# Graph attention on eight cores: the late adjacency codes made by GpSimd

## The edit

GpSimd makes the codes n = 16 to 31, in order, after the last part of `fold` and each as its tile has landed; they count on a semaphore of their own, `late_coded`, on which SyncE's loads from n = 22 on and VectorE's masks of the second half wait. VectorE's codes 16 to 31 are gone.

```diff
+        late_coded = sem("late_coded")
...
-                if n >= ARING:
+                if n >= NJ + ARING:
+                    sp.wait_ge(late_coded, n - ARING - NJ + 1)
+                elif n >= ARING:
                     sp.wait_ge(adj_coded, n - ARING + 1)
...
+            pool.wait_ge(fold_split, 6)
+            for n in range(NJ, 2 * NJ):
+                pool.wait_ge(adj_loaded[n % ARING], 16 * (n // ARING + 1))
+                pool.tensor_scalar(adj_code[:, 1, n - NJ, :], adj_in[:, n % ARING, :], 0.0, float(EDGE),
+                                   ALU.is_gt, ALU.mult).then_inc(late_coded, 1)
             norm_rstd(0, 0, NI)
...
-                dve.wait_ge(adj_coded, NJ * half + CJ * (c + 1))
+                if half:
+                    dve.wait_ge(late_coded, CJ * (c + 1))
+                else:
+                    dve.wait_ge(adj_coded, CJ * (c + 1))
...
-            def coded_by(m):
-
-                c = min(max(m - NCH * (H - 1) + 1, 0), 7)
-                return NJ + (0, 3, 6, 8, 10, 12, 14, NJ)[c]
...
-                for n in range(coded_by(m - 1), coded_by(m)):
-                    code(n)
-
```

## The program it belongs to

```python
Wh = (X @ W).reshape(B, N, H, F)                      # 2048 x 256, 4 heads of 64
e_src = einsum('bnhf,hf->bnh', Wh, a_src); e_dst = einsum('bjhf,hf->bjh', Wh, a_dst)
e = leaky_relu(e_src[:, :, None, :] + e_dst[:, None, :, :], 0.2)
e = where(adj > 0, e, -1e9)
alpha = softmax(e, axis=2)
out = layernorm(x + elu(einsum('bijh,bjhf->bihf', alpha, Wh)))
```

## Baseline

| | before |
|---|---|
| time, median of 3 runs | 214.43 us (213.75 to 215.03) |
| the profiled execution's own time | 215.12 us |
| its span, slowest core | 213.3 us (cores 200.7 to 213.3) |
| TensorE busy | 171.9 us |
| VectorE busy | 156.4 us |
| ScalarE busy | 148.6 us |
| GpSimd busy | 38.1 us |
| `adj_code` on VectorE | 32 instructions, 22.5 us |
| `adj_in` loads | 32 of 512 KB, median 10.9 us from issue to landing |

### One profiled run, no edit

How to read it: one execution, slowest core, us unless ns; L and a number is a source line. 1 busy time by engine, 2 the same in 40 slices (tenths; PEclk the granted TensorE clock), 3 DMA queues, 4 the chain that set the end, 5 groups by cost and what they waited for, 6 DMA issues and landing times.

```text
span 213.3 us, 9283 instructions; the slowest of 8 cores (200.7 to 213.3 us)
## 1 busy us (share of the span) xinstructions
PE 171.9 (81%) x4278; PEld 165.6 (78%) x4278; DVE 156.4 (73%) x273; ACT 148.6 (70%) x182; POOL 38.1 (18%) x38
## 2 busy tenths in 40 slices
PE   7049789667953799999948659999999999999900
PEld 2059779667952699999938659999999999999900
DVE  0031279996999999399999940499899798298770
ACT  2062738992999999999995992039979989710033
POOL 3053666480049200000000000000050000000110
PEclk9857976999999579999995996999999999999985
DMA  2799939998899920000399960020002400000005
GB/s 64 71 287 323 354 114 198 238 289 332 211 228 346 327 91 3 3 3 6 64 237 323 314 250 6 12 94 3 6 3 78 129 3 3 3 6 5 3 0 197
DMA packets 11622, 27.88 MB, mean 131 GB/s; under 512 B 896, under 2 KB 5568, under 8 KB 11584
## 3 DMA queue, kind: packets, MB, share of 16 engines
q1 hardware_dynamic: 11584, 27.30, 43.3%
HBM read 25.17 MB, written 2.13 MB: 128 GB/s over the span
## 4 chain that ended last, share of the span: by engine, by line
PE 60%; DMA 12%; DVE 8%; issue 6%; SPq 5%; POOL 4%; ACT 3%; ACTq 0%
PE banks L1068 56%; DMA adj_in<-adjT 12%; DVE adj_code L606 2%; SPq L313 2%; SPq L335 2%; PE banks L1029 2%; ACT xT_sb L591 1%; ACT sign L501 1%; PE banks L1018 1%; DVE pos L635 1%; PE banks L1045 1%; POOL fold_part L457 1%; POOL fold_part L447 1%; POOL fold_part L460 1%; DVE val_rows L669 1%
## 5 line engine op out<-in xcount | busy, mean ns | idle before, releaser
L1068 PE MATMUL banks<-val_rows,pos 128*128 128x65 f16 x2048 | 111.8, 197 | 15.0 <-issue 10.4
L501 ACT ACTIVATE sign<-s_bc,big_d 128x1024 int8<-128x1024 f32 x113 | 119.0, 1136 | 0.0
L1068 PE MATMUL banks<-val_rows,neg 128*128 128x65 f16 x2048 | 110.8, 197 | 0.0
L1068 PEld LDWEIGHTS banks<-val_rows,pos 128*128 128x128 fp8e4 x2048 | 86.6, 100 | 15.8 <-issue 13.8
L1068 PEld LDWEIGHTS banks<-val_rows,neg 128*128 128x128 fp8e4 x2048 | 85.9, 100 | 0.9 <-issue 0.9
L635 DVE TENSOR_TENSOR pos<-sign,adj_code 128x1024 int32<-128x1024 int32 x32 | 41.4, 1293 | 3.7 <-ACT sign L501 2.0
L606 DVE TENSOR_SCALAR adj_code<-adj_in 128x1024 uint8<-128x1024 int32 x32 | 22.5, 743 | 13.4 <-DMA adj_in<-adjT 13.3
L411 POOL TENSOR_TENSOR rstd<-var_eps,minus_half 128x8 f32<-128x8 f32 (+3 forms) x4 | 5.1, 1270 | 132.5 <-DVE var_eps L825 132.5
L641 DVE TENSOR_SCALAR neg<-pos 128x1024 int32<-128x1024 int32 x32 | 23.5, 736 | 0.3
L521 ACT ACTIVATE expo<-head 128x512 f32<-128x512 f32 x7 | 4.4, 629 | 23.0 <-DVE head L699 23.0
L678 DVE TENSOR_TENSOR row<-banks,lift 128x520 f32<-128x520 f32 x7 | 4.9, 699 | 18.4 <-PE banks L1068 18.3
(11 more groups left out here) (94 smaller groups left out, 124.1 us busy)
## 6 DMA issues: line engine op xcount, KB each, us to landing
adj_in<-adjT SPq DMA_DIRECT2D x32, 512.0 KB, 10.9
s_bc<-s_rows SPq DMA_DIRECT2D x7, 512.0 KB, 9.0
xT_sb<-xT SPq DMA_DIRECT2D x4, 512.0 KB, 12.3
xT_sb<-x SPq DMA_DIRECT2D x2, 1024.0 KB, 13.0
out<-xT_sb SPq DMA_DIRECT2D x4, 256.0 KB, 2.6
out<-xT_sb SPq DMA_DIRECT2D x1, 512.0 KB, 3.0
out<-xT_sb SPq DMA_DIRECT2D x1, 384.0 KB, 2.6
w_aug<-w SPq DMA_DIRECT2D x1, 256.0 KB, 3.0
```

The lines of the kernel that those rows point to most:

```text
L501: a = act.activation(sign[:, m % SRING, i, :].bitcast(I8), s_bc[:, u % SBR, :], ACT.Identity, bias=big_d[:, h, CJ * c + i:CJ * c + i + 1], ...
L1068: i = pe.matmul(slot_of(u, it, g), mask[:, m % RING, k, it * P:(it + 1) * P].bitcast(F8), val_rows[:, u % H, g, j, lo:lo + C], start=opens ...
```

## Timing with the edit

Change in run time: -3.4%.

The changed kernel took 207.25 us (median of 6 runs, 205.87 to 209.86) against 214.49 us for the kernel before on the same chips (6 runs, 213.10 to 216.88). The ratio is 0.966 with a 95% interval of 0.961 to 0.971: 7.2 us faster. In some executions of most kernels the cores of one die run longer at a lower granted clock; all ratios here are of the undisturbed executions, all medians of every one. The profiled execution took 205.87 us; the span of its slowest core is 204.1 us (cores 195.6 to 204.1).

The account below looks back on a forecast made before the run. From 72 us TensorE alone was taken to bound the kernel, with one slow unit. Its 11.8 us loss, less 2 for contention and 3 for remaining burst, gave 7 us: 214.4 - 7 = 207.4 us, range 201.5 to 216 us.

Parts of the forecast that it names:

- the stops are late instruction fetches: In TensorE's unit from 107.6 us: stops of 4.08, 1.60 and 2.21 us, 128 products apart, look like late instruction fetches.
- VectorE's 10 us of codes are not on the chain: On VectorE: the change removes sixteen codes, 16 x 0.63 = 10 us, which is not itself on the chain.
- GpSimd takes 1.5 to 2.5 us a code: GpSimd's late codes: 1.5 to 2.5 us each, from 1.18 us for its 260-column tensor_scalar; all end near 105 to 112 us.
- each load goes out some 30 us sooner: Late adjacency loads: GpSimd is free at 70.8 us, so each slot is released some 30 us sooner, one at a time.
- contention costs 0.8 us a code: VectorE beside GpSimd's codes, 71 to 110 us: loses 0.8 us a code, 13 us in all, against 3.5 us of idle.
- this would cost TensorE 2 us: VectorE's contention passed on to TensorE: 0 to 4 us, entered in the sum as 2 us.
- a burst of the last four loads would still stop TensorE: Near 95 to 100 us, last four loads follow a scores load: 2 to 4 us of stop and lower clock stay.
- The sum: Whole kernel: 11.8 us lost in the unit, less 2 contention, less 3 remaining burst, gives 7 us: 207.4 us.
- The way to the other side: GpSimd's code takes 3 us or more, mostly holding VectorE; 40 us delay starves TensorE, near 222 us; slower 0.24.
- The 11.8 us: Loss in TensorE's unit from 107.6 to 136.1 us, which takes 28.5 us where an ordinary unit takes 16.52 us.

## Afterwards

### Why the prediction held, and which of its steps did not

**The main cause.** The kernel became 7.2 us faster because the ten late loads of the adjacency (the tiles of its second half that wait for a free buffer) no longer come in a burst, but about one each 4 us. Under the burst (512 KB tiles, 278 to 388 GB/s) TensorE stood still for 7.0 us a core, waiting for its own next 256 instructions, and ran at a lower granted clock after it; with the loads spread it stood for 1.7 us. Three things show it. The traces have the fetches of instructions: at the 4.08 us stop of the kernel before, the fetch started 6.2 us after the boundary at which TensorE passed into the last block of 256 that it had, where 0.2 us is usual away from loads, and TensorE went on 1.4 us after the fetch had ended. The changed kernel with its loads let go in bunches of three, three and four, nothing else changed and GpSimd's codes as fast as ever, stopped for 6.6 us and took 213.6 us, a ratio of 0.995 to the kernel before. The old kernel with all codes on VectorE and the loads let go one a chunk, at the chunk's middle, took 208.8 us, a ratio of 0.964 against the change's 0.966.

**That the stops are late instruction fetches** was right. The prediction read it from stops 128 products (256 instructions) apart. With 64 instructions added at TensorE's start the stops came 32 products sooner, after 5 and not 37 products of the unit, and so on, on all cores; and in the trace the fetches at these stops start late.

**That VectorE's 10 us of codes are not on the chain** was right. With no late codes on any engine and the loads still in a burst the kernel took 215.7 us, against 215.8 us for the kernel before beside it (ratio 1.002).

**That GpSimd takes 1.5 to 2.5 us a code** was wrong. It took 3.6 us at the least and 4.0 us in the mean. The estimate scaled a 260-column f32 instruction of 1.18 us; this one reads int32 and writes bytes, which may be why; that was not tested apart. The last code so came at 136 us, and not at 105 to 112 us "before chunk 16 needs the first". The codes of chunks 16 to 18 were still in time; the one of chunk 19 was not, and on four of eight cores TensorE waited about 1 us for it.

**That each load goes out some 30 us sooner** held for the first only: 76.5 us against 102.5 us on the slowest cores. The last went out at 114.0 us against 117.1 us. What paid was that they went out one at a time, as the prediction said. That they were 4 us apart and not about 2 comes of the slow code that it had wrong; whether 2 us would have done as well, no run shows.

**That contention costs 0.8 us a code** held in its size: where a VectorE instruction met a code it took about 0.8 us longer (masks of 2.06 us and not 1.22). The Trainium skill, "SBUF — State Buffer", section "Who interferes with whom", calls the port pair that the two engines share an exclusive lock, held by whoever issues first for its whole instruction while the other fully blocks. The trace differs: beside codes of 3.6 to 4.8 us back to back, VectorE lost 0.4 to 0.9 us at a time, twelve times beside sixteen codes, and the measurement decides. The sum of the excesses of VectorE's instructions from 70 to 138 us is about 11 us, where 13 were forecast. That this would cost TensorE 2 us was wrong: on the slowest core TensorE waited for no mask between 72 and 136 us. (The prediction gave VectorE 3.5 us of idle time in the kernel before; from 71 to 110 us the trace has 3.9 us.)

**That a burst of the last four loads would still stop TensorE**, 3 us with the lower clock, came near in size and not in place. There was no such burst. Of the 1.7 us of stops in the mean, 1.0 us came at boundaries before 95 us, on three cores, 0.2 us at one boundary at 109 us, and 0.5 us was no fetch at all but the wait for GpSimd's last code, 1.0 to 1.2 us on each of four cores, the slowest among them.

**The sum**, 11.8 less 2 less 3 rounded to 7 us, met 7.2 us partly by luck: 2 us of contention did not come, the 3 us that were to stay came otherwise, and a late last code of 1 us was not in it. The 11.8 us (11.9 by the trace) was the loss of the slowest core's unit alone. The mean stretch, all units, gained 7.9 us, which is nearer to what was measured.

**The way to the other side**, a code of 3 us or more that holds VectorE for most of it, came true in its first half only: 4.0 us a code, 0.8 us of hold. Had the hold been as long as the instruction, VectorE would have lost 64 us.

### What to carry to other kernels

An engine that streams two instructions a product lives on its own instruction fetches, and a burst of large loads can starve it while every semaphore it waits on is long set; look for stops charged to no engine at equal distances in instructions, and for the starts of the fetches in the trace. Whoever frees a buffer sets the flow of the loads, so ask of a change not only which engine is relieved but how evenly it lets loads go. A load can be paced against the consumer's progress for the price of one wait on a semaphore, and then its place within the period has to be tried too: half a chunk (2.1 us) took the ratio from 0.991 to 0.964 here.

### What the runs showed of the hardware

- TensorE gets its instructions 256 at a time, 128 products here, and asks for a block when it passes into the one before: in the units with few loads the fetch started 0.2 us (median) after that boundary, and it ran for about 1 us. A fetch that started over 4 us after it stopped TensorE in 83 of 84 cases; one within 2 us did so in 10 of 1657. The longest stop, 7.94 us, came on a core of the kernel with VectorE's codes spread unevenly, where the fetch started 9.8 us after the boundary.
- An even flow does not suffice. At the same mean rate, loads posted 1.1 to 1.5 us before a boundary left 4.8 us of stops a core, and loads posted 2.1 us later left 2.0 us. A single load about 1 us ahead of a boundary put off the fetch to 1.2 to 2.7 us after it; behind one about 3 us ahead it started 0.1 to 1.2 us after it. So the fetch waits for loads that are ahead of it; how it is ordered among their packets inside the DMA engines is not shown.
- GpSimd's tensor_scalar with a comparison and a multiplication, int32 to bytes, 128x1024, took 3.62 us with VectorE idle and 4.0 us in the mean of all sixteen; VectorE's took 0.69 us (median). While GpSimd ran codes without a pause, single VectorE instructions took up to 0.9 us longer, and not a code's whole length.
